# Full attention: the weighted sums of two key tiles in one run of eight column-tiled products

## What was changed

The sums of an even key tile wait for those of the odd one after it. The eight products of both are then issued back to back at unit 9, 17, ..., 57, and those of the last two key tiles in the next head after unit 2. ScalarE copies the finished sums after exponential 4 and no longer 3. The windowed attention keeps its order.

```diff
-    LATE_AT, COPY_AT, TURN_AT, NEG_AT = 2, 3, 8, 58
+    LATE_AT, COPY_AT, TURN_AT, NEG_AT = 2, 4, 8, 58
+    RUN = 2
...
     def groups_after(v):
-        return max((v - 2) // 4, 0)
+        return 2 * max((v - 1) // 8, 0)
...
     def exps_before(g):
-        return 4 * g + 4
+        return 4 * (g // 2 * 2 + 1) + 4
...
                     scores(t, v)
                     if behind and v == head.LATE_AT:
-                        weigh(t.shifted(-1), G - 1)
+                        for g in range(G - head.RUN, G):
+                            weigh(t.shifted(-1), g)
...
             steps(pe, step)
-            weigh(Step(0, LAST, RING), G - 1)
+            for g in range(G - head.RUN, G):
+                weigh(Step(0, LAST, RING), g)
```

More of the change, by code:

```diff
@@ L1056 @@
     LATE_AT, COPY_AT, TURN_AT, NEG_AT = 1, 2, 5, 11
+    RUN = 1
     EARLY, MAX_OVER = 6, 10
```

## The program it belongs to

```python
qkv = x @ W_qkv + b_qkv
q, k, v = jnp.split(qkv, 3, axis=2)          # each reshaped to (B, N, 16, 8)
energy = jnp.einsum('bqhe,bkhe->bqhk', q, k)
attn = jax.nn.softmax(energy, axis=-1) / sqrt(E)
out = jnp.einsum('bihv,bvhd->bihd', attn, v)
return out.reshape(B, N, E) @ W_out + b_out
```

## The kernel as it stood

| | |
|---|---|
| median of 3 runs | 2311.94 us (2309.21 to 2313.14) |
| profiled execution | 2310.06 us |
| its span | 2308.2 us |
| TensorE busy | 1949.1 us, 84% |
| VectorE busy | 1459.4 us, 63% |
| ScalarE busy | 1101.6 us, 48% |
| from 350 to 950 us of the span, inside full attention | TensorE busy 594.6, VectorE 517.1, ScalarE 426.0 of 600 us |

### One profiled run, no edit

One profiled execution on the slowest core, in us unless ns is written; L12 is line 12 of the kernel. 1 busy time (PEld: TensorE's weight loads), 2 busy tenths in 40 slices (PEclk: granted clock), 3 DMA queues, 4 the chain that ended last, 5 costly groups with the idle time before them and its releaser, 6 DMA issues. The chain is left out here.

```text
span 2308.2 us, 40333 instructions
## 1 busy us (share of the span) xinstructions
PE 1949.1 (84%) x11494; PEld 957.3 (41%) x11495; DVE 1459.4 (63%) x3201; ACT 1101.6 (48%) x2109; POOL 576.9 (25%) x625
## 2 busy tenths in 40 slices
PE   3698299999999999998499569999779539997785
PEld 3355112333232223222355354554555326665553
DVE  4666488888888788881566674442544537774443
ACT  2233417777677677778233423333333416665333
POOL 1454200000000000000255326666157400000365
PEclk7799659999999999999599789999799759998998
DMA  7011300000000000000011100000411121100013
GB/s 251 24 36 35 99 21 11 11 12 17 18 12 12 12 12 22 11 1 1 25 35 35 51 1 1 1 1 1 148 33 44 50 97 45 52 34 20 17 46 83
DMA packets 64085, 82.88 MB, mean 36 GB/s; under 512 B 10268, under 2 KB 49820, under 8 KB 63388
## 3 DMA queue, kind: packets, MB, share of 16 engines
q1 hardware_dynamic: 51803, 59.06, 7.8%
q0 software_dynamic: 9984, 20.47, 3.3%
q10 hardware_dynamic: 2112, 1.05, 0.2%
HBM read 58.28 MB, written 21.76 MB: 35 GB/s over the span
## 5 line engine op out<-in xcount | busy, mean ns | idle before, releaser
L1358 DVE TENSOR_REDUCE full_part_max<-ps 128x1 f32<-128x512 f32 x1024 | 635.3, 683 | 102.5 <-PE ps L1251 101.2
L1344 ACT ACTIVATE full_p<-ps 128x512 f32<-128x512 f32 x1024 | 538.9, 601 | 268.6 <-PE ps L1264 266.6
L1251 PE MATMUL ps<-full_ks,full_qs 72*128 72x512 bf16 x1024 | 403.7, 402 | 25.4 <-DMA full_ks<-ones_bf 25.4
L1264 PE MATMUL ps<-full_qs,full_ks 75*128 75x512 bf16 x1024 | 385.8, 387 | 9.7 <-issue 5.3
L1277 PE MATMUL ps<-full_p,full_vh 128*32 128x512 f32 x2048 | 276.2, 612 | 0.8 <-ACT full_p L1344 0.7
L1264 PEld LDWEIGHTS ps<-full_qs,full_ks 75*128 75x128 bf16 x1024 | 97.9, 98 | 315.3 <-ACT full_p L1344 236.9
L1251 PEld LDWEIGHTS ps<-full_ks,full_qs 72*128 72x128 bf16 x1024 | 101.0, 99 | 188.9 <-DVE full_part_max L1358 90.9
L1222 POOL COPY full_vh<-xn 128x128 f32 (+1 forms) x16 | 4.6, 293 | 678.9 <-PE ps L1277 678.8
L1358 DVE TENSOR_REDUCE window_top<-ps 128x1 f32<-128x384 f32 (+1 forms) x256 | 130.8, 536 | 68.4 <-PE ps L1242 68.2
L1344 ACT ACTIVATE window_p<-ps 128x384 f32<-128x384 f32 (+1 forms) x256 | 117.9, 480 | 112.2 <-PE ps L1242 107.6
L1749 POOL TENSOR_TENSOR wide_total<-wide_total,wide_p 128x512 f32<-128x512 f32 x112 | 142.9, 1276 | 71.4 <-ACT wide_p L1847 65.0
(11 more groups left out here) (542 smaller groups left out, 3252.8 us busy)
## 6 DMA issues: line engine op xcount, KB each, us to landing
full_qs<-parts_scratch SPq DMA_DIRECT2D x48, 96.0 KB
full_ks<-parts_scratch SPq DMA_DIRECT2D x16, 288.0 KB
window_qs<-parts_scratch SPq DMA_DIRECT2D x48, 96.0 KB
window_ks<-parts_scratch SPq DMA_DIRECT2D x16, 288.0 KB
L_w<-in_L_ffn_W SPq DMA_DIRECT2D x2, 2048.0 KB, 13.7
L_b<-in_L_ffn_b SPq DMA_DIRECT2D x2, 2048.0 KB, 11.7
parts_scratch<-full_in_parts SPq DMA_DIRECT2D x6, 512.0 KB, 5.1
xn_scratch<-xn SPq DMA_DIRECT2D x12, 256.0 KB, 2.3
```

The source lines that it names most:

```text
L1251: last = nc.tensor.matmul(bank, qs[t.s][0:ROWS, qt * P:(qt + 1) * P], ks[t.s][0:ROWS, keys], start=True, stop=not head.MASKED)
L1264: last = nc.tensor.matmul(bank, ks[t.s][:, kt * P:(kt + 1) * P], qs[t.s][:, queries], start=True, stop=not head.MASKED)
L1344: nc.scalar.activation(p[:, ring, p_cols], exp_bank(t, v)[:, 0:queries.stop - queries.start], ACT.Exp, scale=w.scale).then_inc(exp_ready, 1)
L1358: nc.vector.tensor_reduce(to[:, u:u + 1], max_bank(t, u)[:, 0:keys.stop - keys.start], AX.X, ALU.max).then_inc(max_taken, 1)
```

## Timing with the edit

The edit cost 3.4% of the run time.

The changed kernel takes 2391.71 us (median of 4 runs, 2384.04 to 2394.62) against 2312.54 us of the kernel before (4 runs, 2309.21 to 2315.44). The ratio is 1.0338, with a 95% interval of 1.0309 to 1.0366: slower by 79 us. The span of the profiled execution is 2392.9 us, 84.7 more than the 2308.2 of the one before. The work is the same; the waits grew. L1279 is now the weighted sums, L1253 the maxima product, L1266 the scores, L1348 the exponential, L1362 the row maximum.

The account below looks back on a forecast made before the run. TensorE set the pace before; after the long run VectorE's reductions through three banks would. Five full pairs lose 1.7 us a head, the other three give back 0.6; net 1.1 times 15, 16 us slower: 2328 us, range 2306 to 2346.

Parts of the forecast that it names:

- The run of eight: Weighted sums of two key tiles merged in full attention: one mode entry and exit saved, lasting 1.88 us against 2 x 1.00.
- the start of a run: Weighted sums beginning after the last maxima product where VectorE holds TensorE: 0.33 us behind it.
- The inner pairs: Five full pairs a head, paced by VectorE's reductions through three banks: 5.99 us against 5.70, together 1.7 us lost a head.
- A pair with nine maxima: Two of the five full pairs in a head, with a ninth row maximum: 6.59 us against 6.16.
- The turn of the head: The other three pairs, around the head's turn and where maxima pause: an estimated 0.6 us given back a head.
- other side: Run of eight under about 1.74 us or VectorE catching up better: TensorE sets pace, up to 27 us gained; faster 0.17.

## Review

### Why the prediction was wrong

The direction was right and the size was not: 16 us slower was forecast, with 2346 us as the upper end, and 79 us slower was measured. The main cause is that TensorE, after a weighted-sum run of 1.86 us, has to wait for VectorE, which starts its row maxima afresh and works them off through only three PSUM banks. With reductions of half the width and runs of eight the kernel took 2302.2 us, against 2391.7 with full reductions; the same cut in the kernel with runs of four saved only 23 us (2314.0 to 2291.0). So of the 79 us some 68 vanish, net, once the maxima are cheap. The rest, 11 us by medians whose single executions overlap, lies by the traces in the last head, which has no maxima.

In what follows a pair is the stretch from one run of eight to the next, which covers eight units and was two periods of together 5.70 us before. The turn of a head is the stretch from its run at unit 57, past the transpose of the next head's negative maxima at unit 58, to the run at unit 9 of the next head.

- **The run of eight.** 1.88 us were forecast, 1.86 measured, against twice 1.00 in fours; the start of a run 0.32 us behind the last bf16 product was as said. The saving is real: where VectorE did not hold TensorE, with cheap maxima, a pair took 5.53 us against 5.70. The Trainium skill states that changing the tiling mode drains TensorE (TensorEngine Tiling (Array Packing), Key Properties). The 0.14 us saved per merged pair agree with it.
- **The inner pairs.** The forecast let VectorE's chain of reductions set the end of a pair: the eighth maxima product would start 3.79 us after the run, and the pair last 5.99 us. That held, 3.78 and 5.97 in the trace. A pair with nine maxima takes 6.56, where 6.59 was said. Against the same units before, five such pairs cost 1.6 us a head; 1.7 were forecast. That is about 24 us over 15 heads.
- **The turn of the head: the step that failed.** The forecast sized the three remaining pairs of a head by a guess, as giving back 0.6 us. They cost up to 1.9 us: a regular head is 50.5 us against 46.95, 3.5 more, of which the inner pairs are 1.6. Over 15 heads this one term is off by some 37 us (28 lost where 9 were to be given back). The transpose of the negative maxima now stands behind the run of eight, and VectorE idles 2.05 us instead of 0.84 in front of it. Then it works off ten maxima in a row, and the last of eight products of maxima has to find a free bank before the next run starts. From run to run this stretch took 7.57 us. With the turn put back in fours, and the copy of the finished sums where it was, the wait was 0.61 us, a head took 48.5 to 49.0 us, and the kernel 2353.4 us, 38 us less than the change (the spans of the two traces differ by 41 us: 32 in the 15 heads, 7 in the last head, 2 around them). About 28 us lie in the turns, by the lengths of the 15 heads (64 us in all, less 24 for the inner pairs and 12 for the clock). Not all of it is VectorE: from unit 57 or 58 to unit 9 or 10 a head took 13.8 us in eights against 11.9 in fours, and with cheap maxima still 12.65 against 11.83. So some 0.8 of the 1.9 us stay when VectorE has time to spare; in the trace with cheap maxima TensorE waits there for ScalarE, just behind its copy of the finished sums. Whether the place of that copy is the reason was not tested by itself.
- **The clock and the last head: terms that were not in the sum.** In four heads the granted clock falls from the 2.4 GHz to the 1.2 GHz level for a few us in the slowed turn; other heads pass the same turn at full clock, and what decides between them stays open. In the first of the four the clock read 0.50 from 489 to 495 us, around the run that closes the first stretch of the turn. Such a head takes 2.9 us more (in one of them 8.5 + 8.3 us over the two stretches from run to run, in place of 7.6 + 6.2), some 12 us in all. With the turn in fours twelve of the 15 heads stayed within 48.5 to 49.0 us. The last head adds 16.9 us, from its transpose to the end of its sums 61.2 against 44.3. Without maxima TensorE waits for ScalarE after three products of scores; a pair took 5.38 us at full clock, against 4.80 for two runs of four, and 6.9 to 7.0 once the clock fell (0.76 on the mean), when the run of eight took 3.50 us. With runs of four in this head alone the clock read 1.00 in its second half, the sums ended 45.9 us after the transpose, and the kernel took 2381.0 us, 10.7 less. The Trainium skill says that "the default state is throttled, and activity releases the throttle" (TensorE: Matmul & The Clock Gate, What's actually happening). The last head agrees in so far as TensorE has 145 matmuls in 42 us there in eights and 105 in 20 us in fours; that the fewer matmuls are the cause of the lower clock, and not in part its effect, no run here shows.

Summed from the traces: 24 us inner pairs, 28 the turns, 12 low clock in the turns, 16.9 the last head, 2 before the first head's transpose and 2 behind full attention, 85 us for the 84.7 between the two spans; the medians differ by 79. The prediction's "other side", TensorE still in command and a gain, did not come, as VectorE does not catch up in time: with cheap maxima the next run starts 3.67 us after the last one ends (5.53 less 1.86), with full ones 4.11 us (5.97 less 1.86).

### What to carry to other kernels

Before two bursts of products on the engine that sets the pace are merged to save an entry and an exit, compare the length of the new burst with what the ring feeding its neighbour holds: with three banks at 0.60 us each, VectorE idled 0.36 us per four maxima behind a run of 1.00 us and TensorE did not wait; behind a run of 1.86 us it idled 1.08 us per eight, and TensorE waited for it. Then walk through every place where the burst now stands in front of something short that another engine needs (here one transpose of 0.24 us, once a head), and through the stretches where the companion work is missing. Beside the 24 us of the regular part they cost 28 and 16.9 us here, and in the turns 12 more by the clock.

### What was not expected of the hardware

In the last head the granted clock answered to the order of the same products: in runs of four, with 2.40 us per four exponentials, it reads 1.00 over 20 us, in runs of eight 0.76 over 42 us, although TensorE shows as busy for the same 0.9 of the time (17.94 of 20 us and 37.59 of 42). The clock falls and returns within each pair: the run of eight takes 3.50 us, the three score products behind it again 0.82 us, as at full clock, and ScalarE idles 3.00 us in between, so that the pairs stay at 6.9 to 7.0 us to the end of the head. The modelled busy time of TensorE thus hides what the granted clock shows.
